# One-pass scores from stacked high and low halves in a self-attention stage, with a new order of work

**Profile.** How to read it: one execution, slowest core, us unless ns; L and a number is a source line. 1 busy time by engine, 2 the same in 40 slices (tenths; PEclk the granted TensorE clock), 3 DMA queues, 4 the chain that set the end, 5 groups by cost and what they waited for, 6 DMA issues and landing times. The chain is left out here.

```text
span 1033.8 us, 18374 instructions
## 1 busy us (share of the span) xinstructions
PE 914.8 (88%) x6296; PEld 683.6 (66%) x6296; DVE 645.4 (62%) x1538; ACT 398.7 (39%) x722; POOL 220.5 (21%) x261
## 2 busy tenths in 40 slices
PE   5899999889999998825999995899999999999995
PEld 4766666556666664424777774366788888787872
DVE  4433445655666542475555554788888887887876
ACT  3134445334555534322554542233223433423432
POOL 4041000000000001104222211555532523222200
PEclk9768999889999978967999998899999999999996
DMA  8201111101111111041222222911100001010000
GB/s 231 77 14 43 55 33 43 33 12 35 52 43 43 44 62 65 5 153 50 69 68 68 67 57 90 340 53 41 42 31 11 23 19 31 8 45 1 11 11 21
DMA packets 50384, 56.94 MB, mean 55 GB/s; under 512 B 15590, under 2 KB 41494, under 8 KB 50166
## 3 DMA queue, kind: packets, MB, share of 16 engines
q1 hardware_dynamic: 46885, 46.46, 14.3%
q0 software_dynamic: 3408, 9.31, 3.2%
HBM read 39.58 MB, written 11.40 MB: 49 GB/s over the span
## 5 line engine op out<-in xcount | busy, mean ns | idle before, releaser
L413 DVE TENSOR_REDUCE at_negmax<-ps 128x4 f32<-128x1024 f32 (+1 forms) x96 | 104.1, 1084 | 130.1 <-PE ps L748 129.4
L551 ACT ACTIVATE a_pt<-ps 128x1024 f32<-128x1024 f32 (+1 forms) x96 | 97.7, 1020 | 84.8 <-PE ps L732 84.7
L748 PE MATMUL ps<-at_k,at_q 32*128 32x256 f32 x512 | 78.0, 424 | 5.3 <-DVE at_negmax L413 5.3
L732 PE MATMUL ps<-at_q,at_k 32*128 32x256 f32 x512 | 76.0, 426 | 0.0
L620 POOL TENSOR_TENSOR rstd<-var,minus_half 128x2 f32<-128x2 f32 x16 | 11.2, 699 | 298.4 <-DVE var L372 298.4
L1214 ACT ACTIVATE e_g<-ps,e_b 128x128 f32<-128x128 f32 x156 | 44.6, 368 | 70.6 <-PE ps L1159 70.6
L1168 PE MATMUL ps<-moe_w,e_gTh 128*128 x312 | 61.0, 294 | 11.7 <-DVE e_gTl L1251 11.6
L1669 POOL TENSOR_TENSOR c_qrn<-c_qss,minus_half 128x8 f32<-128x8 f32 x32 | 53.0, 1667 | 74.3 <-DVE c_qss L1770 74.2
L1168 PEld LDWEIGHTS ps<-moe_w,e_gTh 128*128 128x128 f32 x312 | 47.9, 188 | 28.5 <-issue 28.5
L1131 POOL DMA_INDIRECT e_xs<-mo_rows,e_ids x39 | 39.0, 1000 | 119.1 <-PE ps L1140 101.0
L732 PEld LDWEIGHTS ps<-at_q,at_k 32*128 32x128 f32 x512 | 46.0, 197 | 20.1 <-issue 16.8
(11 more groups left out here) (322 smaller groups left out, 2065.7 us busy)
## 6 DMA issues: line engine op xcount, KB each, us to landing
moe_raw<-in_moe_w SPq DMA_DIRECT2D x16, 512.0 KB, 3.9
y_slots<-e_ys SPq DMA_DIRECT2D x39, 128.0 KB, 1.7
at_q<-at_qk SPq DMA_DIRECT2D x32, 64.0 KB
mo_rows<-a_tmp SPq DMA_DIRECT2D x8, 256.0 KB, 2.1
c_w<-in_l_w SPq DMA_DIRECT2D x2, 1024.0 KB, 13.4
c_mT<-m_rows SPq DMA_DIRECT2D x16, 128.0 KB, 3.0
out<-x SPq DMA_DIRECT2D x16, 128.0 KB, 1.7
x<-in_x SPq DMA_DIRECT2D x1, 1536.0 KB, 10.1
```

The costliest lines, as they stand in the source:

```text
L413: dve.tensor_reduce(dst, src, X, ALU.max, negate=True).then_inc(s["maxe"], 1)
L551: act.activation(pt[0:k.NK, r % PT, :, :], ps[0:k.NK, b:b + 2, :], ACT.Exp, scale=float(k.hd) ** -0.5)\
L732: ins = pe.matmul(bank(g, 512, k.NK)[:, n * S:(n + 1) * S], keys(i, c, g)[:, kc * P:kc * P + k.NK], q[i % 3][band(g), c, :], start=True, s ...
L748: ins = pe.matmul(bank(MX + j)[:, o * w:(o + 1) * w], q[f % 3][band(g), c, tt * P:(tt + 1) * P], keys(f, c, g), start=True, stop=True)
```

**Timings so far.**

| what | value |
|---|---|
| time, median of 3 runs | 1043.2 us (1041.29 to 1049.86) |
| profiled execution | 1035.51 us |
| its span | 1033.8 us |
| TensorE busy | 914.8 us, 88% of the span |
| VectorE busy | 645.4 us, 62% |
| ScalarE busy | 398.7 us, 39% |
| a steady period of the self-attention | 25.1 us (VectorE's `var` comes once in each) |
| first product of scores, cross-attention | 47.41 us |

**Reference program.**

```python
Q = (hs @ q_w + q_b).reshape(B, S, H, HD).transpose(0, 2, 1, 3)
K = (hs @ k_w + k_b).reshape(B, S, H, KPH).transpose(0, 2, 1, 3)
V = (hs @ v_w + v_b).reshape(B, S, H, KPH).transpose(0, 2, 1, 3)
scores = jnp.einsum('bhsk,bhtk->bhst', Q[..., :KPH], K) / math.sqrt(KPH)
attn = jax.nn.softmax(scores, axis=-1)
ao = jnp.einsum('bhst,bhtv->bhsv', attn, V)
```

**Patch.** Queries and keys of the self-attention are split in two: ScalarE writes the high halves in fp32r, VectorE the low halves (`ql`). The transfers stack low, high and high halves of the queries, against high, low and high of the keys, in 24 of the band's 32 rows, with the maximum in row 24; `max` and `sc` each become one fp32r product. `qd` has 16 transfers for a self-attention sequence in place of 9. The lists of periods 6 to 14 are new: all eight `max` of a sequence now lie in one period. Cross and self-attention share one tile for the bias of the values, and the queue that loads the self-attention's biases first waits until the cross-attention's values are done (`val`).

```diff
@@ -51,20 +51,20 @@
     -1: orders("max1 xT va0 max2 qk va1 max3 va2 mT va3 first0", "maxe1 xTl val0 maxe2 stats val1 maxe3 val2 xn val3 firste0",
                "xTh qe tanh mTe")}
 LAST_CROSS_ORDER = {
-    2: orders("at sc0 max1 xT sc1 max2 qk sc2 max3 pv0 aoT mT sc3 o pv1 v first0 first1",
-              "te maxe1 xTl maxe2 stats maxe3 wl xn oe ve firste0 firste1",
+    2: orders("at sc0 max1 xT sc1 max2 qk sc2 max3 pv0 aoT mT sc3 o pv1 v",
+              "te maxe1 xTl maxe2 stats maxe3 ql wl xn oe ve",
               "ex0 xTh ex1 qe wh ex2 ave0 aoTh mTe ex3 ave1"),
-    1: orders("at sc0 max2 xT sc1 max3 qk sc2 max4 pv0 aoT sc3 max5 pv1 max6 max7 o v mT first0 first1",
-              "te maxe2 xTl maxe3 wl maxe4 stats maxe5 xn maxe6 maxe7 oe ve firste0 firste1",
+    1: orders("at sc0 xT sc1 qk sc2 max0 pv0 aoT max1 sc3 max2 pv1 max3 o max4 v max5 max6 max7 mT",
+              "te xTl ql maxe0 maxe1 wl maxe2 stats maxe3 oe maxe4 xn maxe5 ve maxe6 maxe7",
               "ex0 xTh ex1 qe wh ex2 ave0 aoTh ex3 ave1 mTe")}
 FIRST_SELF_ORDER = orders(
-    "at sc0 max2 xT sc1 max3 qk aoT sc2 max4 pv0 sc3 max5 o sc4 max6 pv1 sc5 max7 mT sc6 first0 pv2 sc7 first1 v pv3",
-    "te maxe2 xTl maxe3 maxe4 maxe5 wl oe maxe6 maxe7 stats firste0 xn firste1 ve",
-    "ex0 xTh ex1 qe aoTh ex2 ave0 ex3 ex4 ave1 ex5 mTe ex6 ave2 ex7 ave3")
+    "at sc0 xT max0 sc1 qk max1 aoT sc2 max2 pv0 sc3 max3 o sc4 max4 pv1 max5 sc5 max6 sc6 max7 mT pv2 sc7 v pv3",
+    "te xTl maxe0 ql maxe1 maxe2 oe maxe3 maxe4 maxe5 stats maxe6 wl xn maxe7 ve",
+    "ex0 xTh ex1 qe aoTh ex2 ave0 ex3 ex4 ave1 ex5 ex6 mTe ave2 ex7 ave3")
 SELF_ORDER = orders(
-    "sc0 max2 xT sc1 max3 qk sc2 max4 at sc3 pv0 max5 aoT sc4 max6 o pv1 sc5 max7 moT sc6 mT first0 lg pv2 sc7 first1 v pv3",
-    "maxe2 xTl maxe3 maxe4 te maxe5 wl maxe6 oe maxe7 stats firste0 xn firste1 ve",
-    "ex0 xTh ex1 qe ex2 ex3 ave0 aoTh wh ex4 ave1 ex5 moTh mTe ex6 lge ave2 ex7 ave3")
+    "xT sc0 max0 qk sc1 max1 sc2 max2 at sc3 max3 pv0 max4 aoT sc4 max5 o pv1 max6 sc5 max7 moT mT sc6 lg pv2 sc7 v pv3",
+    "xTl maxe0 ql maxe1 maxe2 te maxe3 maxe4 oe maxe5 stats maxe6 wl xn maxe7 ve",
+    "xTh ex0 qe ex1 ex2 ex3 ave0 aoTh ex4 ave1 wh ex5 moTh mTe ex6 lge ave2 ex7 ave3")
 LAST_SELF_ORDER = orders(
     "sc0 sc1 at sc2 zt0 sc3 pv0 zk0 aoT sc4 zk1 o pv1 zv0 sc5 moT zv1 sc6 lg zm0 zt1 pv2 zm1 sc7 zk2 pv3 zk3",
...
+            bv_both = tb("bv", [P, 256])
+            bv = {k.tag: bv_both for k in (CROSS, SELF)}
...
-            zeros = tb("zeros", [P, D])
-            qk = tb("qk", [P, 2, S])
+            halves = tb("qk", [P, 4, S], F32R)
+            qk = halves[:, 1:3, :].bitcast(F32)
             def head_buffers(n):
-                return tb(f"q{n}", [P, NC, S]), tb(f"k{n}", [P, NC, S]), tb(f"v{n}", [P, TPB, H, BAND])
+                w = tb(f"qk{n}", [P, NC, 2, S])
+                return w[:, :, 0, :], w[:, :, 1, :], tb(f"v{n}", [P, TPB, H, BAND]), w
 
             own = head_buffers(0)
...
@@ -296,7 +299,20 @@
             def keys(i, c, g):
                 if kind_of(i).cross:
                     return kk[band(g), c, SC * i:SC * (i + 1)]
-                return k[i % 3][band(g), c, :]
+                return k[i % 3][band(g), c, :].bitcast(F32R)
+
+            def queries(i, c, g):
+                if kind_of(i).cross:
+                    return q[i % 3][band(g), c, :]
+                return q[i % 3][band(g), c, :].bitcast(F32R)
+
+            def without_max(i, a):
+
+                return a if kind_of(i).cross else a[0:3 * SELF.hd, :]
+
+            def max_row(i):
+
+                return CROSS.hd if kind_of(i).cross else 3 * SELF.hd
 
             def values(i, kc, h):
...
+
+                def ql(f):
+                    after(dve, "qh", upto("qh", f + 1))
+                    after(dve, "qd", upto("qd", f))
+                    for u in range(2):
+                        ins = dve.scalar_tensor_tensor(halves[:, 3 * u, :], qk_ps[:, u, :], bqk["b_"][:, u:u + 1], qk[:, 1 - u, :],
+                                                       ALU.add, ALU.subtract)
+                    ins.then_inc(s["qe"], 1)
 
...
+                    cross = kind_of(f).cross
                     for u in range(2):
-                        ins = act.activation(qk[:, u, :], qk_ps[:, u, :], ACT.Identity, bias=bqk[kind_of(f).tag][:, u:u + 1])
-                    ins.then_inc(s["qe"], 1)
+                        high = qk[:, u, :] if cross else halves[:, 2 - u, :]
+                        ins = act.activation(high, qk_ps[:, u, :], ACT.Identity, bias=bqk[kind_of(f).tag][:, u:u + 1])
+                    ins.then_inc(s["qe" if cross else "qh"], 1)
 
                 def mTe(f):
                     after(act, "mT", upto("mT", f + 1))
...
@@ -635,17 +661,24 @@
                         if kf.cross:
                             sp.dma_start(q[f % 3][head, :, :], qk[g % 2 * n:g % 2 * n + n, g // 2, :]).then_inc(s["qd"], 16)
                         else:
-                            sp.dma_start(q[f % 3][head, :, :], qk[g * n:(g + 1) * n, 0, :]).then_inc(s["qd"], 16)
-                            sp.dma_start(k[f % 3][head, :, :], qk[g * n:(g + 1) * n, 1, :]).then_inc(s["qd"], 16)
-                    sp.dma_start(q[f % 3][hd::BAND, :, :], zeros[0:G, :].unsqueeze(1).to_broadcast([G, NC, S]))\
-                        .then_inc(s["qd"], 16)
+                            own = slice(g * n, (g + 1) * n)
+                            for part in range(2):
+                                rows = slice(g * BAND + part * hd, g * BAND + (part + 1) * hd)
+                                pair = halves[own, 2 * part:2 * part + 2, :].rearrange("p u s -> p (u s)").bitcast(F32)
+                                sp.dma_start(both_qk[f % 3][rows, :, :, :].rearrange("r c u s -> r c (u s)"), pair)\
+                                    .then_inc(s["qd"], 16)
+                            high = slice(g * BAND + 2 * hd, g * BAND + 3 * hd)
+                            sp.dma_start(q[f % 3][high, :, :], halves[own, 2, :].bitcast(F32)).then_inc(s["qd"], 16)
+                            sp.dma_start(k[f % 3][high, :, :], halves[own, 1, :].bitcast(F32)).then_inc(s["qd"], 16)
+                    if kf.cross:
+                        sp.dma_start(q[f % 3][hd::BAND, :, :], q[f % 3][BAND - 1::BAND, :, :]).then_inc(s["qd"], 16)
 
                 def nd(f):
 
                     after(sp, "mTe", upto("mTe", f + 1))
-                    hd = kind_of(f).hd
+                    row = max_row(f)
                     for g in range(G):
-                        sp.dma_start(q[f % 3][g * BAND + hd:g * BAND + hd + 1, :, :], nm[g * NC:(g + 1) * NC, :])\
+                        sp.dma_start(q[f % 3][g * BAND + row:g * BAND + row + 1, :, :], nm[g * NC:(g + 1) * NC, :])\
                             .then_inc(s["nd"], 16)
 
...
@@ -730,7 +763,7 @@
                         c, kc = (r // 2 * 2 + n, 0) if k.cross else (r // 2, n)
                         for g in groups(r):
                             ins = pe.matmul(bank(g, 512, k.NK)[:, n * S:(n + 1) * S],
-                                            keys(i, c, g)[:, kc * P:kc * P + k.NK], q[i % 3][band(g), c, :],
+                                            keys(i, c, g)[:, kc * P:kc * P + k.NK], queries(i, c, g),
                                             start=True, stop=True)
                     ins.then_inc(s["sc"], 1)
 
@@ -745,8 +778,8 @@
                     cross, w, u = kind_of(f).cross, kind_of(f).KW, m // 2
                     for c, tt, o in [(c, u, c) for c in range(NC)] if cross else [(u, tt, tt) for tt in range(TPB)]:
                         for j, g in enumerate(groups(m + 1)):
-                            ins = pe.matmul(bank(MX + j)[:, o * w:(o + 1) * w], q[f % 3][band(g), c, tt * P:(tt + 1) * P],
-                                            keys(f, c, g), start=True, stop=True)
+                            ins = pe.matmul(bank(MX + j)[:, o * w:(o + 1) * w], without_max(f, queries(f, c, g))[:, tt * P:(tt + 1) * P],
+                                            without_max(f, keys(f, c, g)), start=True, stop=True)
                     ins.then_inc(s["max"], 1)
 
...
@@ -910,6 +943,7 @@
                     sp.dma_start(raw[0], t["b_wk"].rearrange("(k p) n -> p k n", p=P)).then_inc(s["wb"], 16)
                     sp.dma_start(raw[1], t["b_wq"].rearrange("(k p) n -> p k n", p=P)).then_inc(s["wb"], 16)
                     sp.dma_start(raw[2][:, 0:512], t["b_wv"].rearrange("(k p) n -> p k n", p=P)).then_inc(s["wb"], 16)
+                    sp.wait_ge(s["val"], 4)
                     for dst2, name2 in ((bv, "bv"), (bo, "bo")):
                         sp.dma_start(dst2["b_"][:, :], t["b_" + name2].partition_broadcast(P)).then_inc(s["cb"], 16)
                     sp.dma_start(wo["b_"][:, :, :], t["b_wo"].rearrange("(k p) n -> p k n", p=P)).then_inc(s["cb"], 16)
...
@@ -924,7 +958,7 @@
                     sp.wait_ge(s["zero"], 1)
                     for k2 in k:
```

(19 more changed lines are left out.)

**After the run.** Change in run time: +5.5%.

The kernel takes 1099.9 us (1095.5 to 1102.9, 4 runs) against 1042.2 us (1040.0 to 1049.9) before it: 1.0546 times the time, with an interval of 1.0482 to 1.0609. It is slower, as forecast, but by 58 us and not by 31.

The account below looks back on a forecast made before the run. TensorE was taken to bound the self-attention before, and a chain of VectorE reductions, waits and the TensorE products behind it after. 1043 + 18 + 3 - 4 + 12, with some clock lost, gave 1074 us, range 1045 to 1095.

Parts of the forecast that it names:

- The chain: Self-attention periods: eight reductions in one chain, then 7 us of TensorE products, make a period 28 to 30 us, 3 to 4 more.
- The clock: Gaps in TensorE's work: a lower clock there may cost 5 us.
- five full periods: Self-attention periods at full load: the longer period costs 18 us over all five.
- TensorE's work: Self-attention periods: the shorter score products leave TensorE some 18 us of work a period.
- The periods before: Ahead of the five full periods: 3 us for the first self-attention period, no term for the periods before it.
- The late start: Start: the queue waits for val, then small loads take 7 us, moving the first score products by about 12 us once.
- Smaller products: Self-attention scores: a group falls from 1.13 to about 0.5 us, saving 6 to 7 us a period before the lists' cost.
- given back: Last periods of the self-attention: they give back 4 us.

**Why the prediction was right in direction and wrong in size.**

The main cause is the new order of work, and the lower clock that came with it made it worse than forecast (1074 us, range 1045 to 1095; measured 1099.9 us). The order puts all eight reductions of row maxima of a sequence into one chain with the start of the period, and puts the transposition of the maxima, for which the rest of TensorE's list waits, behind the last of them. With the old fp32 arithmetic and nothing changed but the order, a period went from 25.0 to 36.3 us and the kernel took 1115 us (one run); with the new arithmetic in the old order the period was 27.3 us and the kernel took 1064 us, 1.35% above the kernel before, where the change as made is 5.46% above it. So 4.1 of the 5.5 per cent go with the order.

**The chain was right.** The prediction summed VectorE's work and its waits between a period's first transposes and its last reduction, 23 us, added 7 us of products behind it, and put the period at 28 to 30 us, 3 to 4 us more than before. Its own terms add up to 30.2 us, which is 5 us more than before and 25 us in five periods, and not the 18 us that it took. With work added that changes no value, so that the clock was 1.00 from the transposes to the maxima in four of the five periods, that part took 22.5 us in the period shown, the products behind it 7.4 us, and a period 29.7 us in the mean. Against 25.0 us this is 4.7 us for each of five periods, 23 us, with some of the lower clock still in it.

**The clock was a term that failed.** The prediction gave up to 5 us for the whole kernel to a lower clock in the gaps, worked out from no row. In the five full periods the granted clock was 0.68 in the mean, which between its two levels of 0.50 and 1.00 (1.2 and 2.4 GHz) is the lower one for 64% of the time, and a period took 32.6 us. When TensorE was given more to do in its waits the clock rose to 0.91 and the period fell to 29.7 us: 2.9 us for each, 15 us in five periods, although TensorE did more. That is what the repeats won back, so the clock cost at least that much: between the maxima and the next first transposes it still was at 0.61 to 0.77. The kernel itself gained less, 1099.9 to 1090.1 us by the medians, and there the intervals overlap (1.0482 to 1.0609 times before, against 1.0405 to 1.055). The clock works twice: in the period shown TensorE's products behind the last reduction took 9.3 us and not 7.4, and the product with the output weights, for which VectorE waits inside the chain, took 2.08 us and not 1.1. The prediction treated the gaps as lost time alone and kept the durations of the busy kernel for all that stood between them. TensorE's work, forecast to shrink to some 18 us a period, kept it busy for 25.9 us.

**The periods before were the other term that failed.** For the first self-attention period the prediction had 3 us, and for the two periods before it, whose lists are new too, nothing; the three lost 15 us. By the 5th and 7th load of expert weights the new lists with the old arithmetic lose 14 us there (one run), and the new arithmetic in the old lists 7 us, so most of it is the order. In the last cross-attention period TensorE waited 3.0 us for the maxima's transfer, which had seven more transfers ahead of it; in the first self-attention period it waited up to 2.5 us each time for a reduction; and the clock was 0.74 between 180 and 240 us where it had been 0.86. How these three share the 15 us was not tried.

**The late start was right where it begins.** The small loads that wait for the cross-attention's values moved the first score products from 47.41 to 57.18 us and the next mark, the first load of expert weights, by 13 us; forecast were 12. With the one load moved that has to wait, the products came at 47.50 us and the kernel took 1093.2 us, by the medians 7 us less than with the change. Its runs reach from 1090.4 to 1099.7 us, so what the start costs at the end is between a few us and 13.

**Smaller products, longer periods.** That a score group would shrink was right: it went from 1.13 to 0.50 us at full clock. In the new order this saves 3.7 us a period, 32.6 against 36.3 us with fp32 (one run), less than the 11.3 us that the order adds, its lower clock included. In the old order the period was 27.3 us at a clock of 0.74; more work there raised the clock to 0.87 without a shorter period (27.9 us), and the early products then waited some 3 us a period for the sixteen transfers, 11.4 us of issue. Whether the one limit or the other hides a gain stays open.

The sum by marks of the trace: 13 us at the start, 15 up to period 8, 38 in five full periods (15 that the filled waits won back, 23 that stayed), 7 given back, 59 in all; the prediction had 12, 3, 18, 4 given back, and some 2 to 5 of clock.

**What to carry to other kernels.**

Before an engine that bounds a stage is relieved, write down the chain that is left, engine by engine, and where each in-order list makes the others wait; a faster product is worth little if the next in line then sets the period. Reductions that can be spread over a period should not stand in one run with a transposition at the end that all other work waits for. When the relieved engine is TensorE, price what remains at the lower clock too, for a stage that it no longer fills.

**What the runs showed of the hardware.**

TensorE's clock fell although no single wait was long. In the period shown it was granted 1.00 from 336 to 344 us, with waits of 0.97 and 2.30 us among its products, and 0.50 from 346 to 354 us, in which TensorE was busy all the time. The Trainium skill tells of the like in another kernel (bf16 products of 512 columns) on its page "TensorE: Matmul & The Clock Gate", section "A second HAM failure mode: psum-queue depth-cycling": there TensorE is idle for short times between groups of products, as it cycles through PSUM banks, often enough that its clock swings between the two levels. The trace agrees for this kernel's products of 256 columns, with 0.95 and then 0.54 in neighbouring stretches of 10 us.

Work that changes no value made these periods shorter: with 508 TensorE instructions more the five full periods took 148.4 us in place of 163.1 us. It is no rule: in the old order such work raised the clock from 0.74 to 0.87, and the kernel took 1077.3 us in place of 1064.0 us.
